# Weighing the own values earlier and reordering the end of an attention stage, in a two-layer audio tower

**Profile.** How to read it: one execution, slowest core, us unless ns; L and a number is a source line. 1 busy time by engine, 2 the same in 40 slices (tenths; PEclk the granted TensorE clock), 3 DMA queues, 4 the chain that set the end, 5 groups by cost and what they waited for, 6 DMA issues and landing times.

```text
span 303.2 us, 5961 instructions; the slowest of 8 cores (297.8 to 303.2 us)
## 1 busy us (share of the span) xinstructions
PE 249.2 (82%) x2414; PEld 202.7 (67%) x2414; DVE 192.4 (63%) x386; ACT 155.5 (51%) x355; POOL 75.2 (25%) x93
## 2 busy tenths in 40 slices
PE   8888867845895499689999999994969989977883
PEld 5757656745684178688999999983968535644252
DVE  0024899996999334314536125569994897999931
ACT  1124976643309637635272217459850665949603
POOL 0010586000000000024323032034751324455500
PEclk9999999955599789799999999999695799999795
DMA  7999999100000000009800000044000005300000
GB/s 173 343 305 339 300 321 306 61 0 4 2 1 2 0 4 2 2 11 224 317 6 1 2 2 1 4 113 164 2 0 0 0 0 132 150 1 0 19 0 17
DMA packets 6891, 25.27 MB, mean 83 GB/s; under 512 B 896, under 2 KB 1856, under 8 KB 5968
## 3 DMA queue, kind: packets, MB, share of 16 engines
q1 hardware_dynamic: 6864, 24.90, 26.6%
HBM read 24.60 MB, written 0.29 MB: 82 GB/s over the span
## 4 chain that ended last, share of the span: by engine, by line
PE 25%; DVE 10%; issue 8%; POOL 5%; DMA 4%; ACT 2%; POOLq 0%; ACTq 0%; DVEq 0%; SPq 0%
PE ps_layers L1113 7%; PE ps_layers L1101 6%; POOL scratch L1567 5%; DVE scratch L1527 3%; DVE scratch L1462 3%; DMA w_up_early<-b_c 2%; DMA b_c<-scratch 2%; PE ps_layers L1087 2%; PE ps_layers L1333 2%; PE ps_layers L1071 1%; PE ps_layers L1347 1%; PE ps_layers L118 1%; PE ps_layers L135 1%; PE ps_layers L1313 1%; DVE ps_layers L1502 1%
## 5 line engine op out<-in xcount | busy, mean ns | idle before, releaser
L1442 ACT ACTIVATE scratch<-scratch 128x124 f32<-128x124 f32 x128 | 38.1, 388 | 6.0 <-DVE scratch L1527 3.5
L1527 DVE TENSOR_TENSOR_SCAN scratch<-scratch,ps_layers 128x512 f32<-128x512 f32 x32 | 38.6, 1211 | 0.0
L1333 PE MATMUL ps_layers<-scratch,const 128*128 128x512 f32 x64 | 33.9, 657 | 2.0 <-POOL scratch L1567 2.0
L755 DVE SCALAR_TENSOR_TENSOR scratch<-scratch,vec 128x256 f32<-128x256 f32 x72 | 30.2, 482 | 5.7 <-ACT scratch L589 4.4
L1220 POOL TENSOR_TENSOR scratch<-scratch 128x512 f32<-128x512 f32 x16 | 20.6, 1308 | 47.5 <-DVE scratch L1194 44.0
L1567 POOL TENSOR_TENSOR scratch<-scratch,w_up_early 128x512 f32<-128x512 f32 x16 | 18.5, 1157 | 30.4 <-DVE scratch L1527 19.8
L413 PE MATMUL ps_layers<-scratch 128*128 128x256 f32 x96 | 22.1, 382 | 3.0 <-DMA scratch<-in_Wkqv 1.5
L1113 PE MATMUL ps_layers<-scratch 128*128 128x128 f32 x128 | 18.2, 302 | 7.3 <-DVE scratch L1203 7.3
L1333 PEld LDWEIGHTS ps_layers<-scratch,const 128*128 128x128 f32 x64 | 11.7, 203 | 16.6 <-POOL scratch L1567 8.2
L1113 PEld LDWEIGHTS ps_layers<-scratch 128*128 128x128 f32 x128 | 17.1, 215 | 7.7 <-DVE scratch L1203 7.7
L413 PEld LDWEIGHTS ps_layers<-scratch 128*128 128x128 f32 x96 | 17.7, 190 | 5.9 <-DMA scratch<-in_Wkqv 1.9
(11 more groups left out here) (205 smaller groups left out, 503.7 us busy)
## 6 DMA issues: line engine op xcount, KB each, us to landing
scratch<-in_Wkqv SPq DMA_DIRECT2D x1, 3072.0 KB, 18.6
scratch<-in_x_and_W SPq DMA_DIRECT2D x4, 512.0 KB, 7.4
w_up_early<-in_W_up SPq DMA_DIRECT2D x4, 512.0 KB, 20.5
w_down_early<-in_W_down SPq DMA_DIRECT2D x4, 512.0 KB, 22.2
scratch<-in_W_up SPq DMA_DIRECT2D x4, 512.0 KB, 10.0
scratch<-in_W_down SPq DMA_DIRECT2D x4, 512.0 KB, 11.8
scratch<-in_Wg SPq DMA_DIRECT2D x1, 1024.0 KB, 20.5
scratch<-in_Wo SPq DMA_DIRECT2D x1, 1024.0 KB, 24.4
```

What stands on the lines that cost most here:

```text
L755: dve.scalar_tensor_tensor(own, padded[n % 2][:, kind * SEQ:(kind + 1) * SEQ, j:j + L], tap_weight(kind, n, j), own, ALU.mult, ALU.add).th ...
L1333: pe.matmul(self.ps[:, self.SUMS, :], self.mem.cst["ident"], self.weighed[(i * STATES + n) % Y_BUFFERS].rearrange("p a b -> p (a b)"), sta ...
L1442: a = act.activation(out[:, c, :, 1:L], self.delta[i].rearrange("p c (q l) -> p c q l", l=L)[:, c, :, 1:L], ACT.Exp, scale=self.neg_a[:, w ...
L1527: dve.tensor_tensor_scan(state, self.factor[s % FACTORS].rearrange("p a b -> p (a b)"), self.input_bank(s), 0.0, ALU.mult, ALU.add).then_i ...
```

**Starting point.**

- device time, median of 3 runs: 303.35 us (301.02 to 305.61)
- the profiled execution: its time, its span on the slowest core: 305.03 us, 303.2 us (core 6)
- spans of cores 0 to 7: 301.3, 299.0, 297.8, 300.1, 297.8, 298.1, 303.2, 299.2 us
- mean granted TensorE clock, cores 0 to 7: 0.904, 0.926, 0.914, 0.898, 0.908, 0.897, 0.899, 0.915
- busy on core 6: TensorE matmul, VectorE, ScalarE, GpSimd: 82%, 63%, 51%, 25% of the span
- TensorE's wait for `weighed` (L529, core 6): 4.3 us, once
- TensorE's wait for the low table (L518, core 6): 2.6 us, once
- granted clock on core 6, 96 to 103, 103 to 110, 110 to 117 us: 0.92, 0.59, 1.00

**Task.**

```python
def _delta_rule(q, k, v, alpha, beta, D_param):
    ...
    def step(S, inp):
        qt, kt, vt, at, bt = inp
        ot = jnp.einsum('bhd,bhde->bhe', qt, S)
        ot = ot + D_param[None, :, None] * jnp.sum(qt * kt, -1, keepdims=True) * vt   # the own term
        ...
...
g = (x @ Wg).reshape(Bb, Tt, H, DH)
on = o * jax.lax.rsqrt(jnp.mean(o * o, -1, keepdims=True) + EPS) * onorm_w            # the attention roots
o = g * jax.nn.silu(on)
return o.reshape(Bb, Tt, H * DH) @ Wo
...
h = _L0_tok_ref(x, ...)
h = h + _L0_attn_ref(_layernorm(h, axis=-1), ...)
h = h + _L0_ffn_ref(_layernorm(h, axis=-1), ...)      # 8 experts; its norm is "the first norm" of the title
h = h + _L1_attn_ref(_layernorm(h, axis=-1), ...)
h = h + _L1_ffn_ref(_layernorm(h, axis=-1), ...)      # tanh(h @ weight @ aux1 @ aux2 + bias)
```

**Patch.** The weighing of the own values is cut in two halves. The first comes ahead of the gate copies on ScalarE and the second behind the copy of `first`; the unit part of `low_table` is written ahead of both. On TensorE the own term of the first half comes ahead of the second projection of the shared matrices, that of the second half behind it, and both ahead of `solve_low(0)`. The inverse root of the attention's output is exp(-0.5 ln x) on ScalarE, where it was a square root on ScalarE and a reciprocal on VectorE. On ScalarE the norm of the experts comes ahead of the second silu, on VectorE its scaling ahead of the second gating, and on TensorE the experts' first matrix (`pe_hidden`) ahead of the second output projection, with two idle matmuls in front of it.

```diff
--- before.py
+++ after.py
@@ -304,7 +304,7 @@
         LAST = GROUPS - 1
         SCORE_BANKS = (E_BANK, E_BANK + 1, 0, 1)
         GATE_ORDER = (2, 3, 0, 1)
-        O_STEPS = 3
+        O_STEPS = 2
         CONV_TAPS = 3 * (CONV - 1)
         PADS, CLEARED, FIRST_RAWS = 2, 4, 3
 
@@ -502,13 +502,6 @@
                     mm = pe.matmul(ps[:, V_BANK, m * D:(m + 1) * D], mem.ffn_a1[:, k, m * P:(m + 1) * P],
                                    mem.ffn_wT[:, k, :], start=(k == 0), stop=(k == KD - 1))
             mm.then_inc(ffn_first, 1)
-            pe.wait_ge(ffn_first_kept, 1)
-            for m in range(KD):
-                for k in range(KD):
-                    mm = pe.matmul(ps[:, V_BANK, m * D:(m + 1) * D], first[:, k, m * P:(m + 1) * P], mem.ffn_a2[:, k, :],
-                                   start=(k == 0), stop=(k == KD - 1))
-            mm.then_inc(ffn_summed, 1)
-
             def of_tokens(s, bank, matrix, values, start, stop):
 
                 whole = start and stop
@@ -524,7 +517,7 @@
             def attend_own(s):
                 if s == 0:
                     pe.wait_ge(g_kept, HC // 2)
-                    pe.wait_ge(own_ready, 1)
+                pe.wait_ge(own_ready, s + 1)
                 for half in range(2):
                     pe.matmul(ps[:, 2 * s + half, :], cst["ident"], weighed[:, s, half * BANK:(half + 1) * BANK],
                               start=True, stop=False)
@@ -557,11 +550,17 @@
                 mm.then_inc(out_summed, 1)
 
 
+            attend_own(0)
+            pe.wait_ge(ffn_first_kept, 1)
+            for m in range(KD):
+                for k in range(KD):
+                    mm = pe.matmul(ps[:, V_BANK, m * D:(m + 1) * D], first[:, k, m * P:(m + 1) * P], mem.ffn_a2[:, k, :],
+                                   start=(k == 0), stop=(k == KD - 1))
+            mm.then_inc(ffn_summed, 1)
+            attend_own(1)
             solve_low(0)
-            attend_own(0)
             attend(0)
             solve_low(1)
-            attend_own(1)
             turn(0)
             attend(1)
             pe.wait_ge(loads.o, 16)
@@ -573,8 +572,9 @@
             moe.pe_mean(pe, 0)
             mem.keep_warm(pe, ps[:, 1, 0:IDLE], 1)
             moe.pe_variance(pe, 0)
+            mem.keep_warm(pe, ps[:, 1, 0:IDLE], 2)
+            moe.pe_hidden(pe, 0)
             project_out(1, 0)
-            moe.pe_hidden(pe, 0)
             project_out(1, 1)
 
         @block.scalar
@@ -677,27 +677,32 @@
             act.wait_ge(k_step, 3)
             act.activation(K_INV, K_INV2, ACT.Sqrt).then_inc(k_rooted, 1)
 
-            act.wait_ge(ffn_first, 1)
-            act.wait_ge(turned_back, 2)
-            act.activation(first.rearrange("p a b -> p (a b)"), ps[:, V_BANK, :], ACT.Copy).then_inc(ffn_first_kept, 1)
+            act.wait_ge(kq_ready, HC)
+            act.activation(low_table[:, :, :, HALF:L].rearrange("p s h t -> p (s h) t"),
+                           cst["unit"][:, HALF:L].unsqueeze(1).broadcast_to([P, SUBS * HEADS, L - HALF]),
+                           ACT.Copy).then_inc(low_ready, 1)
+
+            def weigh_own(s):
+                for h in range(HEADS):
+                    at = s * HEADS + h
+                    a = act.activation(weighed[:, s, h * DH:(h + 1) * DH], v_rows[:, s, h * DH:(h + 1) * DH], ACT.Copy,
+                                       scale=OWN_OF_TOKEN[:, at:at + 1])
+                a.then_inc(own_ready, 1)
+
+            act.wait_ge(own_turned, 1)
+            weigh_own(0)
             for k, c in enumerate(GATE_ORDER):
                 act.wait_ge(g_summed, k + 1)
                 act.activation(gate[:, 2 * c:2 * c + 2].rearrange("p a b -> p (a b)"), ps[:, c, :],
                                ACT.Copy).then_inc(g_kept, 1)
+            act.wait_ge(ffn_first, 1)
+            act.wait_ge(turned_back, 2)
+            act.activation(first.rearrange("p a b -> p (a b)"), ps[:, V_BANK, :], ACT.Copy).then_inc(ffn_first_kept, 1)
+            weigh_own(1)
             act.wait_ge(ffn_summed, 1)
             act.activation(mem.ffn_whole.rearrange("p a b -> p (a b)"), ps[:, V_BANK, :],
                            ACT.Copy).then_inc(loads.whole, 1)
-            act.wait_ge(kq_ready, HC)
-            act.activation(low_table[:, :, :, HALF:L].rearrange("p s h t -> p (s h) t"),
-                           cst["unit"][:, HALF:L].unsqueeze(1).broadcast_to([P, SUBS * HEADS, L - HALF]),
-                           ACT.Copy).then_inc(low_ready, 1)
-            act.wait_ge(own_turned, 1)
-            for s in range(SUBS):
-                for h in range(HEADS):
-                    at = s * HEADS + h
-                    a = act.activation(weighed[:, s, h * DH:(h + 1) * DH], v_rows[:, s, h * DH:(h + 1) * DH], ACT.Copy,
-                                       scale=OWN_OF_TOKEN[:, at:at + 1])
-            a.then_inc(own_ready, 1)
+
             def keep_low(s):
                 act.wait_ge(low_summed, s + 1)
                 act.activation(low_v[:, s], ps[:, LOW_V + 2 * s:LOW_V + 2 * s + 2, :].rearrange("p a b -> p (a b)"),
@@ -709,28 +714,30 @@
                                ACT.Square).then_inc(o_squared, 1)
 
             def root_o(s):
-                act.wait_ge(o_step, O_STEPS * s + 2)
-                act.activation(root[:, s], sums[:, s], ACT.Sqrt).then_inc(o_rooted, 1)
+                act.wait_ge(o_step, O_STEPS * (s + 1))
+                act.activation(root[:, s], sums[:, s], ACT.Ln).then_inc(o_rooted, 1)
+                act.wait_ge(o_rooted, 2 * s + 1)
+                act.activation(inv_rms[:, s], root[:, s], ACT.Exp, scale=-0.5).then_inc(o_rooted, 1)
 
             def silu_o(s):
                 act.wait_ge(o_turned, s + 1)
                 act.activation(o_act[s], ps[:, TURNED + 2 * s:TURNED + 2 * s + 2, :].rearrange("p a b -> p (a b)"),
                                ACT.Silu, scale=vec[:, cols["onorm"]:cols["onorm"] + 1]).then_inc(o_acted, 1)
 
+            act.preload_act_table_set(LOG_AND_EXP)
             keep_low(0)
             square_o(0)
             root_o(0)
             keep_low(1)
             act.preload_act_table(ACT.Silu)
             silu_o(0)
-            act.preload_act_table(ACT.Sqrt)
+            act.preload_act_table_set(LOG_AND_EXP)
             square_o(1)
             root_o(1)
+            moe.norm.square(act, 0)
+            moe.norm.invert_root(act, 0)
             act.preload_act_table(ACT.Silu)
             silu_o(1)
-            act.preload_act_table_set(LOG_AND_EXP)
-            moe.norm.square(act, 0)
-            moe.norm.invert_root(act, 0)
             act.preload_act_table(ACT.Sqrt)
             moe.act_hidden(act, 0)
 
@@ -934,9 +941,7 @@
                                          ALU.add).then_inc(o_step, 1)
 
             def scale_heads(s):
-                dve.wait_ge(o_rooted, s + 1)
-                dve.reciprocal(inv_rms[:, s], root[:, s]).then_inc(o_step, 1)
-                dve.wait_ge(o_step, O_STEPS * (s + 1))
+                dve.wait_ge(o_rooted, 2 * (s + 1))
                 dve.tensor_tensor(of_heads(o_norm[s]), of_heads(ps[:, 2 * s:2 * s + 2, :].rearrange("p a b -> p (a b)")),
                                   inv_rms[:, s].unsqueeze(2).broadcast_to([P, HEADS, DH]), ALU.mult).then_inc(o_normed, 1)
 
@@ -958,8 +963,8 @@
             scale_heads(1)
             add_out(0)
             moe.norm.centre(dve, 0)
+            moe.norm.scale(dve, 0)
             gate_heads(1)
-            moe.norm.scale(dve, 0)
             add_out(1)
```

**Estimate beforehand.** The prediction took the first token half of attention to be bound by ScalarE. Core 0 ending 4.3 us below core 6 before, with 0.3 us from the norm, gave 298.8 us from 303.35; range 296.2 to 301.8 us.

**Outcome.** Change in run time: -1.1%.

The changed kernel takes 300.47 us (median of 18 runs, 297.98 to 303.18), the kernel before 305.16 us (18 runs; its first three had given 303.35). The ratio is 0.9891, 95% interval 0.9865 to 0.9917: faster by 1.1%, or 3.3 us of 303.35. Every ratio leaves out slow executions, over 1.5% above their kernel's fastest or with half of the chip at a lower clock; the profiled one of the changed kernel with the old tail (303.73 us) is among them, so only stretches of its cores are read. The medians of all 18 runs lie 4.69 us apart, a ratio of 0.985, so the size of the gain is known only roughly.

What follows compares the result with a forecast made beforehand.

Steps and rivals of the forecast that it cites:

- Main cause: 32 own-value scalings on ScalarE (7.73 us, core 6) came late; done in idle time, attention sums wait for the transpose alone.
- The saving per core: Start of the square of the first half's attention output: 6.4 us saved on core 6, 2.4 us on core 0.
- The roots: Inverse root of the attention's output: logarithm and exponential about as long as root and reciprocal, so nothing saved.
- The tail: Norm ahead of second silu and output projection: between 0.3 us saved and 1 us lost; 0.3 us saved was summed.
- The slowest core: It sets the kernel's time: core 6 would come to 296.8 us, core 0 to 298.9, so core 0 sets the end.
- The starting point: Time of the kernel before, from which the summed savings were taken: 303.35 us.

**Why the direction was right, and where the forecast missed.**

The forecast was 298.8 us, 4.55 below the 303.35 it started from; measured were 300.47 us and a ratio of 0.9891, that is 3.3 us; the medians of all 18 runs of each kernel, 305.16 and 300.47, differ by 4.69. Three steps failed: the saving in the tail, the core that sets the end, and the starting point.

**Main cause, right.** The forecast said that the own values were weighed too late by ScalarE, in 32 small operations that took 7.73 us on core 6, and that once they were done in its idle time the attention sums would wait for VectorE's last transpose alone. That is what happened: from the end of that transpose to the square of the first half's output passed 6.58 us on average over the cores before and 2.36 after. With the early scalings and the early own-term sums alone it was 2.14 us on every core and the kernel ran in 0.984 of the time before (0.976 to 0.993); with the new roots and the new order of the tail alone the kernel was slower, 1.005 (1.001 to 1.010). With the early scalings kept and the own-term sums put back to their old place it was 2.44 us, so it is the time of the scalings that counts. The Trainium skill, "ScalarE: Activation LUTs", section "What ACT_TABLE_LOAD costs", gives an activation 186 ns plus 0.833 ns per element, 93 ns more for an operand per partition, and about 93 ns of overlap with its neighbour; for 64 elements that is an estimate of 0.24 us. The trace agrees: 16 of them take 3.92 us, 0.245 each. That their number sets their price shows in the same trace: a copy of 1024 elements takes 1.02 us, and these 16 have 1024 elements together.

**The saving per core, right.** It said 6.4 us for core 6 and 2.4 for core 0. The gap shrank by 8.48 - 2.39 = 6.09 us on core 6 and by 4.37 - 2.13 = 2.24 on core 0. Five cores had run their own-term sum at half the clock (granted 0.50 on core 6 from 102.4 to 106.4 us; 3.75 us where the others took 1.96) and had most to gain. Moved ahead, it ran at the full clock on all 8. On core 1 of the changed kernel the clock was at half in the sums by `table` (granted 0.51 from 101.3 to 104.8 us) and the gap is 3.72 us; elsewhere it is 2.1 to 2.4.

**The roots, right.** A logarithm and an exponential for a root and a reciprocal were put at nothing. From the end of VectorE's operation ahead of them to the start of the scaling behind them passed 0.57 us before and 0.53 after.

**The tail, wrong: the term of the sum that failed.** The forecast allowed from 0.3 us saved to 1 us lost for the norm ahead of the second silu, and then put the 0.3 us saved into the sum, since a table load of 1.28 us goes away ahead of the norm. The load did go and the norm's square came 1.57 us sooner. But the silu came 4.1 us later. Its input was ready 5.4 us after the second square on every core, and it started at 9.57, behind the norm and behind a table load of its own, which before had run while ScalarE waited. Behind the silu hangs the output projection, which TensorE must finish before the scores. With the experts' first matrix moved ahead of it, 1.4 us of that were left on the cores at full clock, 16.62 us from the second square to the scores where it had been 15.22, more than the loss allowed. The cores that had fallen to half the clock there before won 0.2 us (16.85 to 16.62), among them core 0, for which the sum was made. On average it is a loss of 0.59 us; with the old tail put back into the changed kernel the stretch is 16.00 us again. That this loss reaches the end of the kernel is not shown: with the old tail the mean span of the cores was 295.67 us over three runs, with the new one 295.40 over 17.

**The slowest core, wrong.** The forecast took the profile's core 6 and core 0, subtracted what each would save, and named core 0 as the one that sets the end, at 298.9 us. Core 0's stage did shrink as summed (2.74 us from transpose to scores, where 2.4 + 0.3 was said), but it ended at 295.2 us, and core 7 set the end at 298.4. The sum had taken all that lies behind the stage as fixed for each core. What a core needs behind the scores is 165.8 to 169.6 us before and 164.9 to 169.1 after, and which core gets the long time is not tied to the core: core 7 went from 165.80 to 169.01 us, core 0 from 169.58 to 168.04. Windows of 17 us, 85 us behind the scores, show what it goes with. The changed kernel, core 7 and then core 3:

```profile
214.40:231.40 17.00, 12.84 (x61) 10.98 (x61) 11.65 (x15) 4.23 (x10) 4.46 (x5) 0.66 0.00 0
```

```profile
213.50:230.50 17.00, 14.13 (x94) 11.48 (x93) 14.61 (x18) 6.98 (x16) 6.67 (x7) 0.90 0.00 0
```

The columns are the stretch, its length, busy time and count of TensorE, its weight loads, VectorE, ScalarE and GpSimd, then the granted clock (0.66 on core 7, 0.90 on core 3) and two columns on transfers. From scores to end core 7 took 169.01 us and core 3 164.88. In the same window on all 16 cores of the two profiles, the six that took 168 us or more were granted 0.66 to 0.78, the ten that took 164.9 to 167.0 us 0.80 to 0.90. Why the clock is low there on one core and not on another was not tried. In 17 runs of the changed kernel each of the 8 cores was the slowest at least once. So a single profile's slowest core cannot be carried over to another kernel. The mean over the cores is steadier: in 11 runs of the kernel before it lay between 298.8 and 300.9 us, the slowest core between 301.3 and 305.0. That the largest span came out as the sum had it, 298.6 us said and 298.4 measured, is luck, and so is that the 4.6 us summed lie near the 4.69 between the medians: they are the saving of a core that did not set the end and a tail term of the wrong sign.

**The starting point, wrong.** The forecast summed 4.6 us saved from spans of an execution that had taken 305.03 us, and took them from 303.35, the median of three runs. From 305.03 the same 4.6 us give 300.4, and the changed kernel's profiled execution took 300.21. The kernel before has a median of 305.16 us over 18 runs, so the three that the forecast started from were low by 1.8 us, and the forecast fell 1.67 us below the time measured.

**What to carry to other kernels.**

Look for work that is ready long before it is done: here the factors were there at about 84 us, the scalings ran from 95 to 102.5 us because they stood behind copies in the program's order, and until 91 us ScalarE was idle. Before you reorder a tail to spare a table load, follow the other branch that the move delays: the time at which TensorE finishes the last of its work for the next stage counts, not the branch that got shorter. On a kernel whose slowest core changes from run to run, sum a change over the mean of the cores.

**What the runs showed of the hardware.**

The same idle time does not halve the clock on every core. Before the change, TensorE waited 2.05 us for the norm's square on core 3 and on core 6 alike; the half projection behind it took 1.95 us on core 3 at a granted clock of 1.00 and 3.09 on core 6, where 0.50 was granted from 125.8 to 129.2 us:

```profile
125.78 1.22 PE L135 MATMUL ps_layers<-scratch,const 128*128 128x128 f32 x4 [2.05 <-ACT scratch L130]
126.80 3.09 PE L555 MATMUL ps_layers<-scratch 128*128 128x128 f32 x16
```

With the new tail the waits on core 3 are 0.53 us for the square and 1.11 us ahead of the output projection, and none of the 24 profiled cores of the three kernels with that tail was slowed: both halves took 3.84 us on each. In the stretch from the second square to the scores, the order that avoided the slow clock still lost on average to the one that risked it (16.62 against 16.03 us).

A table load cost 1.28 us and no more. Before the change the load at 124.71 us on core 3 ends at 125.99, and the square behind it starts at 126.00. The Trainium skill, "ScalarE: Activation LUTs", section "What ACT_TABLE_LOAD costs", gives 1.283 us for the load and 1.38 for a drain with it, 2.66 in all. The load agrees. No drain of that length shows here: the silu ahead of the load ends at 124.68, 0.03 us before the load starts.
